# Second layer written out by batch and mixed with the last batch's graph convolution

### What does this kernel compute?

```python
# B, T, D = 8, 1024, 128; adj is 1024 x 1024
x = layernorm(x + L0(x, adj))              # two convolutions, then LSTMs over windows of 1 to 4

def graph_conv(x, adj, w_loop, w_neigh, b):                                      # L1, used twice
    return x @ w_loop + adj @ (x @ w_neigh) + b
h = relu(graph_conv(x, adj, w1_loop, w1_neigh, b1))
h = relu(graph_conv(h, adj, w2_loop, w2_neigh, b2))
x = layernorm(x + (x + h) * 0.5)

A_norm = A + eye(n)                                                              # L2
deg = sum(A_norm, 0) + sum(A_norm, 1) - diagonal(A_norm)
dinv = rsqrt(deg)
agg = (A_norm * dinv[:, None] * dinv[None, :]) @ features       # per batch
h = relu(batchnorm(agg @ W1.T + b1, g1, be1))                   # 256 channels; statistics over all batches
out = batchnorm(h @ W2.T + b2, g2, be2)
x = layernorm(x + out)

x = layernorm(x + attention(x, adj))                                             # L3
```

### Which lines change?

The loop over pairs of batches and the second program block are gone; aggregation, split, linear product, eviction and statistics are functions that take a batch number, and are called one by one in the first block behind the last LSTM unit. The linear products of batches 0 to 2 and the aggregation of batch 2 stand between the parts of the last batch's graph convolution. Batch 2, like 0 and 1, uses the adjacency without its diagonal term. The diagonal is summed into a tile of its own (`DG`) and written back after the last convolution. Batch 7 is scaled, split, multiplied and evicted in halves of 512 nodes. The input rows that the last trail adds come into a buffer of their own (`X7`). Tiles of the second layer have fixed places over tiles that are no longer used. GpSimd makes the mask `PENT` at the end of the same block, when the diagonal is back.

Cut to its core; the parts of ScalarE and VectorE that mirror those shown are left out, as are the removed loop and the placement of tiles:

```diff
+        def pe_agg(pe, b, h, first=0, last=NT - 1):
+            plain = b < WHOLE_W1                                   # WHOLE_W1 = 3
+            hi, lo = Yh[b % 2], Yl[b % 2]
+            if h == 0 and first == 0:
+                y_lo.reach(pe, (b, 0), 1)
+                if b >= 2:
+                    zz_ok.reach(pe, (b - 2, 0), 2)
+            mm = adj_half(AGG[b % 2], hi, lo, h, stop=not plain, sources=range(first, last + 1))
+            if last == NT - 1:
+                if plain:
+                    for t in range(4 * h, 4 * h + 4):
+                        o = PS[:, AGG[b % 2] + h, (t % 4) * P:(t % 4 + 1) * P]
+                        nc.tensor.matmul(o, hi[:, t, :], identr[:, :], start=False, stop=False, skip_group_check=True)
+                        mm = nc.tensor.matmul(o, lo[:, t, :], identr[:, :], start=False, stop=t % 4 == 3, skip_group_check=True)
                 mm.then_inc(agg_ok.sem, 1)
+        def w1_bank(b, c):
+            return 2 if b < WHOLE_W1 else 2 + 2 * c
+        def pe_w1(pe, b, c):
+            a_lo.reach(pe, (b, 0), 2)
+            if b >= WHOLE_W1:
+                if b > WHOLE_W1:
+                    hid_ok.reach(pe, (b - 1, 0), c + 1)
+                elif c == 0:
+                    hid_ok.reach(pe, (b - 1, 0), 2)
+                else:
+                    y2.reach(pe, (L, 0), 2)
+            elif c:
+                hid_ok.reach(pe, (b, 0), 1)
+            elif b:
+                hid_ok.reach(pe, (b - 1, 0), 2)
+            for h in range(2):
+                mm = passes(PS[:, w1_bank(b, c) + h, :], W1Th[:, c, :], W1Tl[:, c, :], Ah[:, halves[h]], Al[:, halves[h]], True, True)
+            mm.then_inc(w1_ok.sem, 1)
+        def pe_w1_last(pe, h):
+            a_lo.reach(pe, (L, 0), h + 1)
+            for c in range(NHC):
+                hid_ok.reach(pe, (L - 1, 0), c + 1)
+                passes(PS[:, 2 + 2 * c + h, :], W1Th[:, c, :], W1Tl[:, c, :], Ah[:, halves[h]], Al[:, halves[h]], True, True).then_inc(w1_last, 1)
+        def dve_z_last(dve, h):
+            agg_ok.reach(dve, (L, 0), h + 1)
+            a_lo.reach(dve, (L - 1, 0), 2)
+            nc.vector.tensor_tensor(ZZ[:, halves[h]], PS[:, AGG[L % 2] + h, :], dinv_row[:, halves[h]], ALU.mult).then_inc(zz_ok.sem, 1)
+        def dve_diagonal(dve):
+            for (hi, ts), (lo, _) in zip(diagonal_blocks(ATh), diagonal_blocks(ATl)):
+                nc.vector.tensor_tensor(DG[:, ts], hi.bitcast(F32), lo.bitcast(F32), ALU.add).then_inc(diag_in, 1)
+            dve.wait_ge(diag_in, 2)
+            nc.vector.tensor_tensor(DG[:, :, :], DG[:, :, :], ident[:, :].rearrange("p (o w) -> p o w", o=1).broadcast_to([P, NT, P]), ALU.add).then_inc(diag_in, 1)
+        def dve_diagonal_back(dve):
+            dve.wait_ge(diag_in, 3)
+            pt.reach(dve, (L, 0), 6)
...
@@ @tensor
-                for u in range(NU):
-                    pe_fill(pe, u, None, (B - 1, 0))
-                    if u == 0:
-                        gate_read.reach(pe, (B - 1, 0), NGATES)
-                        for h in range(2):
-                            pe_early_agg(pe, 1, tiles(F0h), tiles(F0l), h)
+                last = (L, 0)
+                gate_read.reach(pe, last, NGATES)
+                pe_agg(pe, 1, 0, 0, 3)
+                pe_trail_ht(pe, last)
+                pe_agg(pe, 1, 0, 4, NT - 1)
+                pe_agg(pe, 1, 1)
+                pe_w1(pe, 0, 0)
+                pe_trail_x1(pe, last)
+                pe_w1(pe, 0, 1)
+                pe_trail_neigh(pe, last, 0)
+                pe_w1(pe, 1, 0)
+                pe_trail_conv(pe, last, 0, 0, 15)
+                pe_w1(pe, 1, 1)
+                pe_agg(pe, 2, 0)
+                pe_trail_neigh(pe, last, 1)
+                pe_agg(pe, 2, 1)
+                pe_trail_conv(pe, last, 1, 0, 15)
+                pe_w1(pe, 2, 0)
+                pe_trail_back(pe, last)
+                pe_w1(pe, 2, 1)
+                pe.wait_ge(diag_ok, 2)
+                for b in range(3, B):
+                    pe_agg(pe, b, 0)
+                    if b > 3:
+                        pe_w1(pe, b - 1, 0)
+                        pe_w1(pe, b - 1, 1)
+                    pe_agg(pe, b, 1)
+                pe_w1_last(pe, 0)
+                pe_w1_last(pe, 1)
@@ @scalar
+                act_a(act, 0)
+                y_high(act, 2)
+                act_hidden(act, 0, 0)
+                act_fill(act, 2, None, last)
+                act_hidden(act, 0, 1)
+                act_fill(act, 3, None, last)
+                act_a(act, 1)
+                act_hidden(act, 1, 0)
+                act_fill(act, 4, None, last)
+                act_hidden(act, 1, 1)
+                y_high(act, 3)
+                act_fill(act, 6, None, last)
+                act_a(act, 2)
+                act_fill(act, 9, None, last)
...
+                for b in range(3, L):
+                    act_a(act, b)
+                    if b + 2 < B:
+                        y_high(act, b + 2)
+                    if b == L - 1:
+                        act_a_last(act, 0)
+                    act_hidden(act, b, 0)
+                    act_hidden(act, b, 1)
+                act_a_last(act, 1)
...
@@ @vector
+                dve_z(dve, 0)
+                dve.wait_ge(x7_in, 16)
+                pt.reach(dve, last, 1)
+                nc.vector.tensor_tensor(flat(XN[:, :, :]), X7[:, :], bank2(PT), ALU.add).then_inc(dt_.sem, 1)
+                dt_.reach(dve, last, 1)
+                norm.dve_stats(dve, last, 1, XN)
+                dve_a(dve, 0)
+                y_low(dve, 2)
+                norm.scale(dve, nc.vector, last, 1, XN, XN)
+                dve_z(dve, 1)
+                dve_hidden(dve, 0, 0)
+                dve_fill(dve, 3, None, last)
+                dve_a(dve, 1)
+                dve_hidden(dve, 0, 1)
+                dve_diagonal(dve)
+                dve_hidden(dve, 1, 0)
+                dve_hidden(dve, 1, 1)
+                y_low(dve, 3)
+                dve_fill(dve, 6, None, last)
+                dve_z(dve, 2)
+                dve_a(dve, 2)
+                dve_diagonal_back(dve)
+                dve_fill(dve, 10, None, last)
+                dve_hidden(dve, 2, 0)
+                y_low(dve, 4)
+                norm.scale(dve, nc.vector, last, 2, tiles(Z1), tiles(Z1))
+                dve_hidden(dve, 2, 1)
+                for b in range(3, L):
+                    dve_z(dve, b)
+                    dve_a(dve, b)
+                    if b + 2 < B:
+                        y_low(dve, b + 2)
+                    if b == L - 1:
+                        dve_z_last(dve, 0)
+                        dve_a_last(dve, 0)
+                    dve_hidden(dve, b, 0)
+                    dve_hidden(dve, b, 1)
+                dve_z_last(dve, 1)
+                dve_a_last(dve, 1)
+                for h in range(2):
+                    for c in range(NHC):
+                        dve_hidden_last(dve, h, c)
```

More of the change, by code:

```diff
@@ L143, in program @@
         lstm = ExitStack()
+        wi_at = nc.sbuf_base
         WIh = sb(lstm, "WIh", [P, SKIPS, 4, P], F32R)
@@ L150, in program @@
         R0, Z0 = (sb(lead, n, [P, T]) for n in ("R0", "Z0"))
+        hn_at = nc.sbuf_base
         HN = sb(lead, "HN", [P, TPAD])
@@ L904, in dve_fill @@
                 norm.dve_stats(dve, l, 2, tiles(Z1))
+        TW = NT * (D + 2)
+        hw_at = nc.sbuf_top - B * TW * 4
+        pent_at = hw_at - NT * T * 2
+        HW = nc.alloc_sbuf_tensor_at("HW", [P, B, TW], F32, offset=hw_at)
+        PENT = nc.alloc_sbuf_tensor_at("PENT", [P, NT, T], BF16, offset=pent_at)
+        HP1 = nc.alloc_sbuf_tensor_at("HP1", [P, B, T], F32, offset=wi_at)
+        Ah = nc.alloc_sbuf_tensor_at("Ah", [P, T], F32R, offset=hn_at)
+        Al = nc.alloc_sbuf_tensor_at("Al", [P, T], F32R, offset=hn_at + 4 * T)
+        DG = nc.alloc_sbuf_tensor_at("DG", [P, NT, P], F32, offset=hn_at + 8 * T)
+        X7 = R0
+        X2 = [XL, tiles(Z0)]
+        Yh, Yl = [N0h, tiles(F0h)], [N0l, tiles(F0l)]
+        ZZ = B0
+        AGG = (PL, 0)
+        WHOLE_W1 = 3
         x2_in = [sem(f"x2_in{s}") for s in range(2)]
@@ L909, in program @@
         diag_in, diag_hi, diag_ok = sem("diag_in"), sem("diag_hi"), sem("diag_ok")
[L910 to L914, removed]
+        agg_ok = Signal("agg_ok", 2)
+        zz_ok, a_hi, a_lo = Signal("zz_ok", 2), Signal("a_hi", 2), Signal("a_lo", 2)
+        w1_ok, hid_ok = Signal("w1_ok", NHC), Signal("hid_ok", NHC)
+        w1_last, hid_last = sem("w1_last"), sem("hid_last")
+        hid_read = sem("hid_read")
@@ new lines, in program, with hidden, index, ahead @@
+        pent_ok, x7_in = sem("pent_ok"), sem("x7_in")
+        L = B - 1
+        def hidden(c, b):
+            return HW[:, b, 0:T] if c == 0 else HP1[:, b, :]
+        def index(b):
+            i, plus, mul = b
+            return i * mul + plus
+        def ahead(b, n):
+            i, plus, mul = b
+            return (i, plus + n, mul)
+        def y_high(act, b):
```

(174 more changed lines are left out.)

### What did one profiled run look like?

One profiled execution on the slowest core, in us unless ns is written; L12 is line 12 of the kernel. 1 busy time (PEld: TensorE's weight loads), 2 busy tenths in 40 slices (PEclk: granted clock), 3 DMA queues, 4 the chain that ended last, 5 costly groups with the idle time before them and its releaser, 6 DMA issues. The chain is left out here.

```text
span 1251.0 us, 16413 instructions
## 1 busy us (share of the span) xinstructions
PE 1090.0 (87%) x5914; PEld 923.1 (74%) x5914; DVE 730.0 (58%) x1598; ACT 528.2 (42%) x911; POOL 362.4 (29%) x328
## 2 busy tenths in 40 slices
PE   6887999999999999999999799857995658888885
PEld 5666878888788788788888687636882348888885
DVE  6545554644744744735735644136544659999993
ACT  3275333443433433423434422104435246666655
POOL 1101001211301301301300300209003628878985
PEclk9999899999999999999999899988997868889897
DMA  8000000010010010100200100001101320001002
GB/s 255 23 12 1 18 1 1 17 34 0 17 34 0 17 34 0 38 12 0 67 0 0 34 1 17 17 18 68 34 1 67 102 100 2 1 1 35 18 17 68
DMA packets 34681, 36.88 MB, mean 29 GB/s; under 512 B 1309, under 2 KB 29002, under 8 KB 34634
## 3 DMA queue, kind: packets, MB, share of 16 engines
q1 hardware_dynamic: 34512, 36.25, 9.0%
q10 hardware_dynamic: 90, 0.02, 0.0%
q0 software_dynamic: 32, 0.00, 0.0%
HBM read 27.88 MB, written 8.39 MB: 29 GB/s over the span
## 5 line engine op out<-in xcount | busy, mean ns | idle before, releaser
L787 ACT ACTIVATE gate<-PS,cols 128x256 f32<-128x256 f32 (+2 forms) x312 | 155.8, 566 | 208.0 <-PE PS L94 196.8
L1728 PE MATMUL PS<-wh,v 128*128 128x129 f32 x1024 | 137.1, 299 | 14.6 <-DVE xr L1647 11.5
L1728 PEld LDWEIGHTS PS<-wh,v 128*128 128x128 f32 x1024 | 134.1, 215 | 16.0 <-ACT v L1487 13.4
L1571 POOL TENSOR_TENSOR v<-v,PENT 128x1024 f32<-128x1024 f32 x64 | 135.2, 2135 | 19.6 <-DVE v L1630 19.6
L92 PE MATMUL PS<-XSh,WIh 128*128 128x256 f32 (+2 forms) x312 | 116.8, 374 | 16.9 <-DVE XSl L832 7.5
L92 PE MATMUL PS<-ATh,N0h 128*128 128x512 f32 x320 | 127.2, 398 | 0.0
L93 PE MATMUL PS<-ATl,N0h 128*128 128x512 f32 x320 | 125.3, 392 | 0.0
L94 PE MATMUL PS<-ATh,N0l 128*128 128x512 f32 x320 | 125.0, 391 | 0.0
L842 DVE TENSOR_TENSOR IG<-gate 128x256 f32<-128x256 f32 (+2 forms) x48 | 24.0, 499 | 172.5 <-ACT gate L787 172.5
L590 POOL TENSOR_SCALAR VE<-MV 128x8 f32<-128x8 f32 x16 | 6.2, 385 | 389.9 <-DVE MV L532 389.9
L92 PE MATMUL PS<-ATh,N1h 128*128 128x512 f32 x256 | 106.5, 416 | 12.5 <-DVE N1l L869 12.5
(11 more groups left out here) (251 smaller groups left out, 2373.9 us busy)
## 6 DMA issues: line engine op xcount, KB each, us to landing
NAT<-in_adj_dram SPq DMA_DIRECT2D x8, 512.0 KB, 7.8
XL<-in_x_dram SPq DMA_DIRECT2D x8, 512.0 KB, 4.0
XN<-in_x_dram SPq DMA_DIRECT2D x8, 512.0 KB, 3.6
x_dram<-Z SPq DMA_DIRECT2D x8, 512.0 KB, 3.0
XA<-x_dram SPq DMA_DIRECT2D x8, 512.0 KB, 3.2
out_dram<-xo SPq DMA_DIRECT2D x8, 512.0 KB, 3.2
XL<-x_dram SPq DMA_DIRECT2D x4, 512.0 KB, 3.3
XL<-in_adj_dram SPq DMA_DIRECT2D x4, 512.0 KB, 3.2
```

What stands on the lines that cost most here:

```text
L787: nc.scalar.activation(gates[g][:, 0:n], PS[:, g, 0:n], ACT.Tanh if g == GATE_G else ACT.Sigmoid, bias=col(C_LSTM + 4 * (p - 1) + g)).then ...
L1571: nc.gpsimd.tensor_tensor(V[j][:, :], V[j][:, :], PENT[:, j, :], ALU.add).then_inc(m_ok.sem, 1)
L1728: mm = nc.tensor.matmul(att(t), V[j][:, t * P:(t + 1) * P], WH[b % NW][:, j, :], start=(j == 0 and t % 3 == 0), stop=(j == NT - 1), skip_g ...
```

### How fast was the old version?

| | |
|---|---|
| time, median of 3 runs | 1253.66 us (1252.39 to 1253.67) |
| the profiled execution: its time, its span | 1253.13 us, 1251.0 us |
| busy share of TensorE, VectorE, ScalarE, GpSimd | 87%, 58%, 42%, 29% |
| mean granted clock of TensorE | 0.939 |

### What was predicted before the run?

TensorE was taken as the limit in the second layer's steady part, with the loss around it; 18 + 4.6 + 6.7 + 5 - 1.7 = 32.6, about 33 us, gave 1220.5 us, between 1214 and 1230.

### Faster or slower?

Run time went down by 2.7%.

The changed kernel takes 1219.16 us (median of 4 runs, 1217.38 to 1222.24) against 1253.57 us for the kernel before, a ratio of 0.973 with a 95% interval of 0.9709 to 0.9751. The profiled execution took 1219.49 us, its span is 1217.7 us.

What follows compares the result with a forecast made beforehand.

Steps and rivals of the forecast that it cites:

- Seam: Between last convolution and second layer: TensorE's 18.0 us wait for `Al` of batch 0 goes, with 2.6 us of low clock.
- 2 us of low clock that should go inside the convolution: Inside the last batch's graph convolution: another 2 us lost to TensorE's low clock was claimed as gain.
- Short waits between the engines: During the last convolution: 4.7 us of waits on `N1l` and about 6 us of short handoffs go, less 4 that stay.
- a hole of 4 us that stays: Before batch 1's linear product: TensorE waits about 4 us, as `Ah` and `Al` stand behind `N1h` and `N1l`.
- Tail: From the last aggregation's scaling to the last statistics: 11.8 us halves to about 6.5, 5 us won.
- The identity products added for batch 2: On TensorE: 16 added identity products for batch 2 cost about 1.7 us.
- The way to end slower: Mixed stretch: new short waits keep TensorE's clock low, some 260 products cost 52 us, about 1273 us; slower 0.03.
- The diagonal is ready before its first user, batch 3: In the second layer: the diagonal is ready before batch 3 needs it, so no wait was counted for it.

### Why was the prediction right, and where a term was off?

The forecast was 1220.5 us, from a sum of 33 us, most of it TensorE's waits and low clock around the seam of the two layers; measured were 1219.16 us, 34.4 us less than before. Below, the stretch is the time in one trace from the last LSTM output to the first instruction of the batch norm's parameters; it went from 176.73 to 143.11 us, 33.6 us less.

**Main cause.** Before, TensorE stood still for 18.0 us between the last graph convolution and the second layer. It waited for `Al` of batch 0, which VectorE reached only after the last residual, its statistics, the normalization and the diagonal. VectorE's timeline before (start, duration, line; idle before and releaser):

```profile
832.61 1.22 DVE L901 SCALAR_TENSOR_TENSOR Z<-XN,PS 128x1024 f32<-128x1024 f32 x1 [17.14 <-PE PS L125]
...
838.99 2.14 DVE L542 TENSOR_SCALAR Z<-Z,MV,RSTD 128x128 f32<-128x128 f32 x8 [2.24 <-POOL RSTD L592]
841.04 1.29 DVE L1047 TENSOR_TENSOR Z<-ATh,ATl 128x896 f32<-128x896 f32 x2
...
844.88 1.29 DVE L1055 TENSOR_TENSOR ATl<-Z,ATh 128x896 fp32r<-128x896 f32 x2
846.89 1.23 DVE L1211 TENSOR_TENSOR B<-PS,dinv_row 128x1024 f32<-128x1024 f32 x1 [0.72 <-PEq L939]
849.24 1.23 DVE L1213 TENSOR_TENSOR Al<-B,Ah 128x1024 fp32r<-128x1024 f32 x1 [1.12 <-ACT Ah L1197]
```

From 832.61 us to the end of `Al` at 850.47 this is 17.9 us: 8.4 for residual, statistics and normalization, 5.1 for the diagonal, 0.7 for the block's end, 3.6 for scaling and split of batch 0. The change lets VectorE make this `Al` ahead of the convolutions (done at 785.7 us of the span) and sum the diagonal beside them. The runs show that VectorE's order decides over this hole:

- With TensorE's work unmixed again (convolutions first, then the second layer), but VectorE's early order kept, the seam stayed closed: a wait of 0.2 us. The kernel took 1231.88 us, its stretch 153.12 us.
- With VectorE's order put back as well (and ScalarE's share of batch 0's split with it), in one program block all the same, the wait was 17.3 us; the kernel took 1244.42 us, its stretch 168.74 us.
- With all mixed and only the diagonal late, TensorE waited 12.9 us for it; the kernel took 1234.21 us, 15 us more than the changed kernel. So the early split is not enough without the early diagonal.

By the stretch, the way from 176.73 to 143.11 us divides so, with the steps taken in this order: 8.0 us for the tail in halves, which is 6.5 us shorter, and the smaller changes (176.73 to 168.74), 15.6 us for VectorE's order (to 153.12), 10.0 us for the mixing (to 143.11). Of the 10.0, 5.9 are shorter waits (11.1 to 5.2 us) and 4.0 are time that TensorE spent on the same products at a lower clock. The block boundary as such is in the 8.0 and can't be much: before, VectorE's first instruction of the new block followed 0.72 us after its last of the old one (846.17 to 846.89 us).

**Seam: a wait of 18.0 us that goes, and 2.6 us of low clock behind it.** Right. No wait is left there, and TensorE's time not busy in the whole stretch fell from 35.38 to 7.17 us (176.73 - 141.35 and 143.11 - 135.94). In 832 to 856 us, where before the granted clock was 0.64 and then 0.50, it is 1.00.

**2 us of low clock that should go inside the convolution.** This step failed. Before, some eight products behind a wait on `N1l` at 815.5 us ran 0.43 us apart instead of 0.23. After, that wait is gone, but behind the new hole of 3.5 us eight products from 799.71 us on do the same. The slow stretch moved instead of going: these eight cost some 1.5 us (3.30 us instead of eight times 0.23), so of the 2 us hardly anything was won.

**Short waits between the engines: 4.7 us on `N1l` and 6 us of others, less a hole of 4 us that stays.** Right: the waits apart from seam and tail were 10.8 us (4.7 on `N1l`, 2.6 before the first transposes, and 1.2, 1.2 and 1.1) and are 4.4 us (3.5, 0.5, 0.4), a gain of 6.4 against 6.7. The hole was named with its cause, that `Ah` and `Al` of batch 1 stand behind `N1h` and `N1l`: VectorE makes `N1l` at 795.69 us and `Al` right behind it at 796.83 us, and TensorE goes on at 798.10.

**Tail, from the last scaling to the last statistics: 5 us won by halves.** The mechanism was right, the size was too small: 11.8 us became 5.25, so 6.5 us. The forecast did not name that TensorE keeps its full clock when the wait shrinks from 3.66 to 0.8 us: the six products behind it run 0.23 us apart instead of 0.43, by an estimate from these rows 1.2 us. With the last batch whole again the kernel took 1225.87 us, 6.7 us more. That this 1.5 us too little made up for the 1.5 us of the step that failed is luck.

**The identity products added for batch 2: 1.7 us.** Right: the first eight take 0.84 us of TensorE (820.93 to 821.77 us), 16 about 1.7.

**The way to end slower: new short waits keep TensorE at its lower clock through the mixed stretch, for 52 us.** It did not happen: the mean granted clock in the stretch rose from 0.91 to 0.99.

**The diagonal is ready before its first user, batch 3.** Right, with little to spare: back at 845.7 us, wanted at 847.23. It does not come sooner, since VectorE stands idle for 9.32 us until TensorE is through the last convolution, which still reads the adjacency without its diagonal term, and writes the diagonal back from 843.17 us on.

The Trainium skill, page Perfetto Trace Analysis, section Optimization Strategy, advises to find the gaps on the engine that limits, to see what they wait for and to make those dependencies start sooner, and says of regimes with different limits that "performance may be improved by interleaving those regimes". The runs agree with both and part them here: 15.6 us for the sooner dependency, 10.0 us for the interleaving.

What limits these numbers: the last LSTM output, with the same work ahead of it in all kernels, came out up to 3.7 us apart in the traces. In the kernel with the work unmixed and VectorE's early order it is 2.7 us later than in the changed kernel, and 2.4 us of that arose at 100 to 106 us of the span, where TensorE was at its lower clock for longer (granted clock in 101 to 104 us 0.50 against 1.00). So the parts above go by the stretch, one trace each; by the whole times the three steps are 9.1, 12.5 (1244.42 - 1231.88) and 12.7 us. What the aggregation ahead of the first transposes and the block's end are worth inside the first step was not measured.

### What carries over to other kernels?

When the limiting engine stands still at the seam of two stages, look at the queue of the engine that it waits for: work that the next stage needs first, and that is ready early, should not stand behind the last stage's closing steps. Here the split of the first batch and the diagonal, both made ahead of those steps, closed a hole of 18 us and gave 15.6 us, and mixing the two stages on the limiting engine gave a further 10 us. Everything that the next stage needs has to move: with 5 us of work left behind the closing steps, 15 us were lost again. At the end of a stage, halves shorten the last chain, and the shorter wait can also save the clock of the products behind it.

### What did the runs show of the hardware?

Whether TensorE's clock falls behind a wait is not told by that wait's length alone. A wait of 2.37 us on `N1l` was followed by products 0.43 us apart at 815.5 us in the kernel before, and, but for the first step, by products 0.23 to 0.24 us apart at 796.7 us in the same trace:

```profile
796.68 0.50 PE L92 MATMUL PS<-ATh,N1h 128*128 128x512 f32 x1 [2.37 <-DVE N1l L869]
797.01 0.39 PE L93 MATMUL PS<-ATl,N1h 128*128 128x512 f32 x1
...
815.53 0.63 PE L92 MATMUL PS<-ATh,N1h 128*128 128x512 f32 x1 [2.37 <-DVE N1l L869]
815.95 0.63 PE L93 MATMUL PS<-ATl,N1h 128*128 128x512 f32 x1
```

In the changed kernel the products behind the 3.5 us hole ran, after a first step of 0.34 us, 0.23 to 0.24 us apart, and eight slow ones came only after them:

```profile
798.10 0.50 PE L92 MATMUL PS<-Ah,W1Th 128*128 128x512 f32 x1 [3.50 <-DVE Al L1036]
798.44 0.40 PE L93 MATMUL PS<-Al,W1Th 128*128 128x512 f32 x1
798.68 0.39 PE L94 MATMUL PS<-Ah,W1Tl 128*128 128x512 f32 x1
...
799.71 0.63 PE L92 MATMUL PS<-ATh,N1h 128*128 128x512 f32 x1
800.14 0.63 PE L93 MATMUL PS<-ATl,N1h 128*128 128x512 f32 x1
...
803.24 0.40 PE L92 MATMUL PS<-ATh,N1h 128*128 128x512 f32 x1
803.48 0.40 PE L93 MATMUL PS<-ATl,N1h 128*128 128x512 f32 x1
```

The distance from one start to the next is 0.43 us at the lower level (1.2 GHz; granted clock 0.50 for the twelve products from 850.52 us on in the kernel before) and 0.23 us at the higher (2.4 GHz; granted clock 1.00 in the steady part); single steps lay between the two (0.3 to 0.4 us), but no run of products. The Trainium skill, page TensorE: Matmul & The Clock Gate, section What's actually happening, tells of two states of which the throttled one is the default, with activity releasing the throttle. These rows agree: there are two levels, and after eight products at 0.43 us those from 803.24 us on are back at 0.23.
